# Routing the second expert layer group by group, into a DRAM region for each expert

## The diff under test

The second routing is done group by group: a group's tokens are ranked within their experts, counting on from the groups before, and written by indirect transfers into a DRAM region that each expert has, 1,032 bytes a row: normalized row, residual, gate, token number. Groups 0 and 1 are ranked and written during the scan, groups 2 and 3 after it. A table names 9 full tiles after groups 0 and 1, 8 more after group 2, and the other 22 at the end. One block, `tail`, holds the exit of the last group and all 39 tiles; tiles 0 to 16 stand between the exit's steps in the engines' programs. Rows are loaded by plain transfers that SyncE starts; for the first 17 tiles so are W1 and the biases, and W2 is read in place. The diff, cut:

```diff
+GATE_AT, TOKEN_AT, ROW = 2 * D, 2 * D + 1, 2 * D + 2
+RANKS = NT + 1
+SPARE = USED - NT
+SETS = ((0, 9), (9, 17), (17, USED))
+RANK_OPS, TABLE_OPS = 15, 16
+RANKED = [RANK_OPS, 2 * RANK_OPS, 3 * RANK_OPS + TABLE_OPS, 4 * RANK_OPS + 2 * TABLE_OPS]
...
         first_normalization(nc, T, a)
         route(nc, T, "r0_", T.bank[LOGITS][:, 0:E * NT])
-        experts(nc, T, "e0_", 0, T.ffn_out)
+        experts(nc, T)
 
         scan(nc, T)
-        finish_attention(nc, T)
-        route(nc, T, "r1_", T.logits[:], scatter=True)
-        experts(nc, T, "e1_", 1, out.rearrange("b l d -> (b l) d"))
+        tail(nc, T, out.rearrange("b l d -> (b l) d"))
     return nc
...
+    def rank(self, dve, g, op, scores, inner, totals, counts_ready, scores_ready):
...
+        elif op == 3:
+            made = dve.tensor_reduce(best, self.weighed[:], AX.X, ALU.max)
+        elif op == 4:
+            made = dve.tensor_tensor(self.pick[:].rearrange("p e j -> p j e"), self.weighed[:], over_e(best), ALU.is_equal)
...
+        elif op == 11:
+            made = dve.tensor_copy(self.to[:, g, :], self.best[:])
...
+        made.then_inc(chain, 1)
+    def take_exps(self, act, g):
+        act.wait_ge(self.chain, RANKED[g] - RANK_OPS + 2)
+        act.activation(self.exps[:], self.shifted[:], ACT.Exp).then_inc(self.exps_made, 1)
+    def count(self, pe, g, into):
+        pe.wait_ge(self.chain, RANKED[g] - RANK_OPS + 5)
+        pick = self.pick[:].rearrange("p e j -> p (e j)")
+        pe.matmul(into[:, 0:E * GT], self.T.since[:], pick, start=True, stop=True)
+        return pe.matmul(into[:, E * GT:2 * E * GT], self.T.all_ones[:], pick, start=True, stop=True)
+    def scatter(self, pool, g, landed, half):
+        for n in range(4 * half, 4 * half + 4):
+            j = TIME_GROUPS[g].start + n * (L // P)
+            pool.indirect_dma_start(self.T.region, bass.IndirectOffsetOnAxis(ap=self.to[:, g, n:n + 1], axis=0), self.T.row[:, j, :],
+                                    None).then_inc(landed, 16)
...
+    def table(self, dve, n, op):
...
+                    if k % 4 == 3 and k >= 11:
+                        pool.wait_ge(N.normed, GT * (k // 4 - 1))
+                        pool.wait_ge(T.ranker.chain, RANKED[k // 4 - 2])
+                        T.ranker.scatter(pool, k // 4 - 2, T.scattered[0], 0)
+                        T.ranker.scatter(pool, k // 4 - 2, T.scattered[0], 1)
...
+                            if lo <= t - start + lo < hi:
+                                T.ranker.rank(dve, g, t - start + lo, T.logits[:], T.ranker.counted[:, 0:E * GT], T.ranker.counted[:, E * GT:],
+                                              (side_taken, side_no["counts", g] + 1), (side_taken, side_no["logits", g] + 1))
+                    start = 14 * CH + 8
+                    if 0 <= t - start < TABLE_OPS:
+                        T.ranker.table(dve, 0, t - start)
...
+    def root(self, dve):
+        for n in range(GT):
+            dve.wait_ge(self.stats_made, n + 1)
+            dve.bn_aggr(self.stat[:, n, :], self.raw[:, n, :]).then_inc(self.aggregated, 1)
+        dve.wait_ge(self.aggregated, GT)
...
+        dve.tensor_scalar(rstd.bitcast(I32), tmp.bitcast(I32), -1.0, float(0x5f3759df), ALU.mult, ALU.add).then_inc(self.chain, 1)
+        for n in range(3):
+            dve.wait_ge(self.chain, 3 * n + 3)
+            dve.tensor_tensor(tmp, var, rstd, ALU.mult).then_inc(self.chain, 1)
+            dve.wait_ge(self.chain, 3 * n + 4)
+            dve.scalar_tensor_tensor(tmp, tmp, -0.5, rstd, ALU.mult, ALU.mult).then_inc(self.chain, 1)
...
+def tail(nc, T, to):
...
+        K = T.ranker
+        OUTS, AHEAD = 14, 5
...
+                def turn_in(i):
+                    pe.wait_ge(loaded[i % AHEAD], in_place(i))
+                    if i >= 1:
+                        pe.wait_ge(xt_made, i)
+                    pe.transpose(turn[:, 0:P], rows[i % OUTS][:, 0:D], T.ident[:]).then_inc(turned, 1)
...
+                def go_up(i):
+                    pe.wait_ge(xt_made, i + 1)
+                    if i >= EARLY:
+                        pe.wait_ge(w_made, i - EARLY + 1)
+                    if i >= 2:
+                        pe.wait_ge(h_made, i - 1)
...
+                def go_down(i):
+                    e = pe.value_load(T.tile_expert[0:1, i:i + 1], min_val=0, max_val=E - 1)
+                    pe.wait_ge(h_made, i + 1)
+                    if i >= 1:
+                        pe.wait_ge(out_made, i)
+                    for c in range(FC):
+                        last = pe.matmul(down[:, 0:D], hidden[i % 2][:, c, :], table[:, bass.ds(e * WROW + W2_AT + c * D, D)],
+                                         start=(c == 0), stop=(c == FC - 1))
+                    last.then_inc(down_made, 1)
+                def stages(first, end):
+                    for i in range(first, end):
+                        if i + 2 < USED:
+                            turn_in(i + 2)
+                        go_up(i)
+                        if i >= 1:
+                            go_down(i - 1)
...
+                K.count(pe, 2, scores).then_inc(counted, 1)
+                turn_in(0)
+                turn_in(1)
+                stages(0, 6)
...
+                stages(6, 7)
+                pe.wait_ge(xt_taken, 2)
+                pe.wait_ge(K.chain, RANKED[2])
+                score(LAST_TILES)
+                stages(7, 8)
+                K.count(pe, 3, scores).then_inc(counted, 1)
+                stages(8, USED)
+                go_down(USED - 1)
...
+                gelu(0, 1)
+                H.normalize_act(act, range(4))
+                gelu(1, 6)
...
+                    act.activation(T.xt[:, part(half), :], halves[half][:].rearrange("p (j t) -> p j t", t=P), ACT.Copy).then_inc(xt_taken, 1)
+                gelu(6, 7)
+                K.take_exps(act, 3)
+                gelu(7, USED)
...
+                def take_weights(i):
+                    e = dve.value_load(T.tile_expert[0:1, i:i + 1], min_val=0, max_val=E - 1)
+                    dve.wait_ge(out_made, i - AHEAD + 1)
+                    dve.tensor_copy(weights[i % AHEAD][:], table[:, bass.ds(e * WROW, W2_AT)]).then_inc(w_made, 1)
+                def give_out(i):
...
+                def steps(first, end):
+                    for i in range(first, end):
+                        if i >= 2:
+                            give_out(i - 2)
+                        if i + 2 < USED:
+                            take_x(i + 2)
+                        if EARLY <= i + 2 < USED:
+                            take_weights(i + 2)
...
+                rank(2, 0, 5)
+                add(0)
+                add(1)
+                take_x(0)
+                take_x(1)
+                H.root(dve)
+                steps(0, 1)
+                dve.wait_ge(H.chain, H.ROOT_OPS)
+                H.normalize_dve(dve, range(4, GT))
+                rank(2, 5, RANK_OPS)
+                steps(1, 2)
+                expand(0)
+                steps(2, 3)
+                expand(1)
+                steps(3, 4)
+                N.root(dve)
+                dve.wait_ge(N.chain, N.ROOT_OPS)
+                N.normalize_dve(dve, range(4))
+                steps(4, 5)
+                table_of(1)
+                steps(5, 7)
+                rank(3, 0, 5)
+                steps(7, 8)
+                rank(3, 5, RANK_OPS)
+                steps(8, 9)
+                table_of(2)
+                steps(9, EARLY - 2)
+                dve.wait_ge(K.chain, TABLED[2] - 2)
+                steps(EARLY - 2, USED)
+                give_out(USED - 2)
+                give_out(USED - 1)
+            @block.gpsimd
...
+                def give(first, end):
+                    for i in range(first, end):
+                        where = bass.IndirectOffsetOnAxis(ap=rows[i % OUTS][:, TOKEN_AT:TOKEN_AT + 1].bitcast(U32), axis=0)
+                        pool.wait_ge(out_made, i + 1)
+                        if i < EARLY:
+                            pool.indirect_dma_start(to, where, outs[i % OUTS][:], None).then_inc(stored[i % OUTS], 16)
...
+                def scatter(g):
+                    pool.wait_ge(K.chain, RANKED[g])
+                    for half in range(2):
+                        K.scatter(pool, g, T.scattered[g - 1], half)
+                scatter(2)
+                give(0, 5)
+                pool.wait_ge(N.dve_normed, 4)
+                pool.wait_ge(N.act_normed, 4)
+                scatter(3)
+                give(5, USED)
+                def load(first, end):
+                    for i in range(first, end):
+                        if i >= AHEAD:
+                            sp.wait_ge(out_made, i - AHEAD + 1)
+                        if i >= OUTS:
+                            sp.wait_ge(stored[i % OUTS], 16 * (i // OUTS))
+                        at = sp.value_load(K.tile_row[0:1, i:i + 1], min_val=0, max_val=(RANKS * E + SPARE - 1) * P)
```

(201 more changed lines are left out.)

300 lines of the change are left out of this document (211 added, 89 removed).

## The program it belongs to

```python
x = x + 0.5 * _L0_ffn_ref(_layernorm(x), Wr, W1, b1, W2, b2)      # top 1 of 8 experts, 128 -> 512 -> 128, gelu
x = x + _L0_attn_ref(_layernorm(x), in_w, in_b, conv_w, ..., ln_b)
x = x + 0.5 * _L0_ffn_ref(_layernorm(x), Wr, W1, b1, W2, b2)

# in _L0_attn_ref: a scan over 512 steps, then the exit
    s = jnp.clip(s * A + b_t[:, None, :] * x_t[:, :, None], -10.0, 10.0)
    y = jnp.sum(c_t[:, None, :] * s, axis=-1)
  y = ys.transpose(1, 0, 2) * silu(z)
  h = y @ out_w.T + out_b + residual
  return layernorm(h) * ln_w + ln_b

# in _L0_ffn_ref
  router_probs = softmax(x @ Wr)
  out = p_max * (gelu(x @ W1[e] + b1[e]) @ W2[e] + b2[e])         # e = argmax of router_probs
```

## Baseline

| | before |
|---|---|
| median of 3 runs | 769.0 us (763.85 to 769.89) |
| profiled execution | 771.84 us, span 769.4 us |
| PE busy | 683.5 us (89%) |
| VectorE (DVE) busy | 620.0 us (81%) |
| GpSimd (POOL) busy | 307.7 us (40%) |
| ScalarE (ACT) busy | 278.2 us (36%) |

### One profiled run, no edit

The page is one execution under the profiler, slowest core; times in us unless marked ns, Lnnn a source line. Parts: engine busy times, 40 slices in busy tenths (PEclk is TensorE's granted clock), DMA queues, the critical chain, the costliest instruction groups (busy, mean ns, idle before and its releaser), DMA issues. The chain is left out here.

```text
span 769.4 us, 17192 instructions
## 1 busy us (share of the span) xinstructions
PE 683.5 (89%) x5813; PEld 517.7 (67%) x5813; DVE 620.0 (81%) x2787; ACT 278.2 (36%) x973; POOL 307.7 (40%) x340
## 2 busy tenths in 40 slices
PE   7967999569999999999999999999999885887764
PEld 7956999436566667666666666666565665886663
DVE  6494676229999999999999999999999567666552
ACT  2313666244231114634334533324160231444432
POOL 0037760474342263234542441122040003777775
PEclk8577999789899999999999999999796776799998
DMA  9801221110000000000320000400000421322221
GB/s 276 214 1 51 85 77 43 42 31 2 1 1 3 1 29 2 2 2 2 59 27 1 2 1 3 56 1 2 1 2 1 56 55 8 85 62 71 67 63 29
DMA packets 40422, 29.15 MB, mean 38 GB/s; under 512 B 9037, under 2 KB 36401, under 8 KB 40336
## 3 DMA queue, kind: packets, MB, share of 16 engines
q1 hardware_dynamic: 34464, 16.13, 9.5%
q0 software_dynamic: 5392, 11.90, 5.8%
q10 hardware_dynamic: 480, 0.04, 0.1%
HBM read 17.08 MB, written 11.42 MB: 37 GB/s over the span
## 5 line engine op out<-in xcount | busy, mean ns | idle before, releaser
L1344 DVE CUSTOM_DVE_ANT_0 sc_state<-sc_scaled,bank 128x128 f32<-128x128 f32 x1024 | 246.1, 281 | 19.3 <-PE bank L1008 18.3
L1336 DVE TENSOR_TENSOR sc_scaled<-sc_state,bank 128x128 f32<-128x128 f32 x1024 | 243.3, 278 | 0.0
L1008 PE MATMUL bank<-sc_xd,sc_wb 32*128 32x256 f32 x1024 | 184.9, 420 | 5.0 <-DVE sc_state L1344 4.4
L1008 PEld LDWEIGHTS bank<-sc_xd,sc_wb 32*128 32x128 f32 x1024 | 110.5, 191 | 70.0 <-issue 44.7
L649 ACT ACTIVATE e_hidden<-bank,e_weights 128x128 f32<-128x128 f32 x312 | 89.3, 369 | 96.8 <-PE bank L615 96.8
L706 POOL DMA_INDIRECT e_rows<-tokens,take_from x78 | 85.1, 1091 | 36.2 <-issue 17.4
L664 DVE COPY e_weights<-tables 128x1156 f32 x78 | 62.6, 803 | 34.8 <-issue 34.7
L1023 PE MATMUL bank<-sc_state,sc_cm 128*32 128x128 f32 x2048 | 86.6, 289 | 0.0
L615 PE MATMUL bank<-e_xt,e_weights 128*128 128x128 f32 x624 | 86.1, 283 | 0.0
L624 PE MATMUL bank<-e_weights,e_hidden 128*128 128x128 f32 x624 | 83.9, 278 | 0.7 <-ACT e_hidden L649 0.7
L1006 PE MATMUL bank<-in_t,ident 128*128 128x256 f32 x256 | 82.8, 406 | 1.3 <-issue 0.8
(11 more groups left out here) (243 smaller groups left out, 809.7 us busy)
## 6 DMA issues: line engine op xcount, KB each, us to landing
tokens<-xn SPq DMA_DIRECT2D x8, 512.0 KB, 6.2
ffn_out<-e_outs SPq DMA_DIRECT2D x39, 64.0 KB, 1.5
x<-L_attn_x SPq DMA_DIRECT2D x4, 512.0 KB, 6.7
tables<-L_ffn_W SPq DMA_DIRECT2D x1, 2048.0 KB, 8.8
tables<-L_ffn_W SPq DMA_DIRECT2D x8, 256.0 KB, 7.4
tokens<-x SPq DMA_DIRECT2D x4, 512.0 KB
e_rows<-tokens,take_from POOLq DMA_INDIRECT x78, 2.9
out<-e_outs,give_to POOLq DMA_INDIRECT x39, 2.3
```

What stands on the lines that cost most here:

```text
L1008: last = pe.matmul(u_bank[pair % 4][:, h * 256:(h + 1) * 256], wb[rows, m, h, a, :], xd[rows, m, :, :].rearrange("p i d -> p (i d)"), star ...
L1336: dve.tensor_tensor(scaled[:, h, :], state[:, old, h, :], decay[:, h, :], ALU.mult).then_inc(steps, 1)
L1344: dve._custom_dve(ADD_CLIP, out=state[:, new, h, :], in0=scaled[:, h, :], in1=u_bank[pair % 4][:, at:at + D], s0=10.0, s1=-10.0).then_inc( ...
```

## On the chip

New time over old: 1.0195, so slower.

| | before | after |
|---|---|---|
| median, 10 runs each | 768.2 us | 784.65 us (778.1 to 790.64) |
| ratio to before | | 1.0195 (95% interval 1.0156 to 1.0234) |
| profiled execution, span | 771.84 us, 769.4 us | 788.7 us, 786.9 us |
| last read of the scan's state by PE | 606.2 us | 615.5 us |
| from there to the end | 163.2 us | 171.4 us |

Slower by 2%: the scan takes 10.3 us longer (from its first clip to that read 432.2 us before, 442.5 after), and what follows, where 45 us of closing and routing without an expert tile were to be filled, takes 8 us longer as well.

A forecast was written before the change was run, and what follows sets the result against it. VectorE was taken to bound the scan and early tiles, PE's work the late tiles: scan end 616 + early part 52 + late tiles 54 + start and drain 8 = 730 us, 80% range 711 to 752.

The forecast's parts named there:

- The scan: In the scan, where VectorE is always busy, 46 added small VectorE operations cost about 9 us; it ends near 616 us.
- The late tiles: Last 22 tiles: 2.3 to 2.6 us each, from PE's 2.0 us plus register load and single output bank; 54 us.
- The early tiles: Behind the scan, 17 tiles between closing steps: VectorE's work sets this part, with waits some 50 to 55 us.
- The rival that came true: Behind the scan, in-order queues couple tiles to late-starting loads: 4 us per tile, end near 780 us; slower by over 1%: 0.04.

## Looking back

### Why the prediction was wrong

**The cause.** The change makes the kernel slower, 784.65 us against 768.2, because the second expert layer's loads are asked for too late, and PE, whose queue is in order, stands before them for 48.2 us. A tile's load starts only when the output of the tile five before it is made, and PE stands at the transpose of a tile before it may finish the tile three before it. So output, issue, load, transpose and products form a loop that carries two tiles; among the last 22 tiles it took 5.7 to 8.7 us. Room for the rows was not what lacked: they have 14 buffers, and five is the constant by which a load waits, with five buffers for weights and transposed tiles. With eight in place of five and nothing else changed, the kernel took 747.1 us: 37.5 us less, and 2.9% faster than before the change. With the late loads alone released by the transpose, not by the output, it took 764.7 us; with four buffers 938.0 us.

**The scan: right.** 46 small VectorE operations were to lengthen it by about 9 us, to 616 us; it grew by 10.3 us and ended at 615.5, and the operations sum to 10.5 us. The agreement to a microsecond is partly luck: over the seven traces with the new scan its growth was 5 to 14 us, 9 on average, against the one trace before, and no run left the operations out.

**The late tiles: the step that failed, with the early ones.** The sum gave the last 22 of the 39 tiles 2.3 to 2.6 us each, 54 us in all, from PE's 2.0 us in the first expert layer and a little for a register load and a single output bank. They took 76.6 us. That sum priced engines and left out the length of the loop from an output to the load that it releases. With eight buffers they took 53.0 us, PE busy for 52.8 of them: the price of PE's work had been right, register load and output bank included.

**The early tiles: mis-sized.** VectorE's work, with waits, was to set the part with the first 17 tiles and the closing steps at 50 to 55 us; it took 85.3 us with VectorE busy for 40.9, near the 42 us that its work had been put at. What was missing is PE: its own work there, which the sum did not price, kept it busy for 50.6 us at a mean granted clock of 0.81, and on top of that it waited 19.0 us for weights and 9.4 us before the first late tile's rows. In those 9.4 us SyncE issued eight writes of padding rows one after the other; with these writes put between loads the kernel took 776.2 us, 8.4 less. With eight buffers the part still took 72.5 us, some 20 us more than forecast, and the kernel stayed 17 us above the forecast of 730. For that rest the profile shows PE waiting 13.3 us for outputs that VectorE makes behind closing steps, and 7.1 us for the rows of tile 17. How it divides between these queues isn't settled: with eight buffers, moving the padding writes to GpSimd gave 746.1 us, no measurable gain, and putting them between SyncE's loads gave 751.8, no gain either.

**The rival that came true.** The prediction named it: in-order queues that couple the tiles to loads started only when a buffer five tiles back is free, at 4 us for each of 39 tiles, 780 us. Measured from the end of the scan to the last output, 616.5 to 778.4 us, it was 4.15 us a tile, 5.0 in the early part and 3.5 in the late one. The 4 us had not been worked out, so how close it came is luck; the mechanism is not. What kept it a tail of small chance was that the loop had not been added up: load 2.1 us, issue 0.7, transpose 0.3, two groups of products 1.9, sum and output 0.7 are 5.7 us for two tiles at best, and all but the first two stood in the trace of the kernel before.

**The clock made it worse.** In the profile after, a group of eight matmul records took 0.90 us at 2.4 GHz and 1.71 at 1.2 GHz. Groups at 1.2 GHz mostly followed PE's longer waits: after 9.4 us before tile 17's rows the first two groups took 1.71 and 1.72 us. The length of one wait does not settle it: after 2.5 us (to 728.9 us) the groups ran at 2.4 GHz, after 2.4 us (to 767.9 us) at 1.2. With four buffers, and PE idle about half the time, the granted clock behind the scan stayed at a mean of 0.63 to 0.65 and a loop took 7.7 us. The Trainium skill, "TensorE: Matmul & The Clock Gate", Part 1, says that the array falls back to the lower of two levels when idle and is released by activity; the traces here agree, with those two durations.

**Why plain loads did not end the wait.** Rows went from indirect to plain transfers, and 129 KB still took a median of 2.1 us to land (1.9 to 3.6), where the gather before took 2.9. The Trainium skill, "DMA: Bandwidth & Descriptors", section "Anatomy of one DMA — SWDGE (gpsimd) path", puts a fixed cost of about 2 us on a transfer whatever its size, most of it the completion; that is told of GpSimd's path, and SyncE's loads here come close to it with 2.1 us. Such a time is hidden by asking early, and with eight buffers no wait for a load was left but 7.1 us ahead of tile 17.

### What to carry to other kernels

When work is handed to prefetched loads, add up the whole loop from the event that frees a buffer to the one that frees the next: issue, transfer, and every step that an in-order engine does between the load's use and the release. Divide it by the tiles that it carries, here the number of buffers (five) less three, and compare that with the engine's time for a tile; busy shares don't show it. Let a load wait for no more than what it overwrites: the late loads fetched only rows, which had 14 buffers, and waiting for the transpose of the tile five before instead of its output won 20 us.

### What the runs showed of the hardware

- SyncE issued its transfers one after the other. A transfer whose address it reads from SBUF cost it about 1.2 us (eight padding writes started from 689.0 to 697.2 us), an early tile with two of them about 2.4 us; that is more than PE's 2.13 us a tile.
- One buffer fewer cost 153 us, 784.65 to 938.03, in part because the waits also lowered PE's granted clock, to a mean of 0.63 to 0.65 behind the scan (the loop's products took 3.43 us instead of 1.9); three more won 37.5 us.
- One and the same VectorE operation, the gates of a group written into the token rows (8 values for each partition, 4,128 bytes apart), took 0.17 us in 3 of 14 cases inside the scan and 0.85 to 1.02 us in the other 11 (two in each of seven traces), and 0.17 to 0.18 us behind the scan. The distance between the values is the same each time and so doesn't by itself explain the 0.85 to 1.02 us; what does stays open.
